# A second layer norm with channels on the partitions: mean and variance by matrix products, root by ScalarE, residual by TensorE

## The chip, the core and the metric

The kernel runs on one core of one Trainium2 chip. The metric is device time in microseconds, median of several executions. The engines are TensorE (PE in the profile), VectorE (DVE), ScalarE (ACT), GpSimd (POOL) and the DMA queue of SyncE (SP); each runs its own list of instructions in order, and they meet at semaphores.

## What is computed

```python
def reference(...):                       # x is (4, 1024, 256), float32
    mod = (silu(c) @ wmod).reshape(4, 6, 1, 256)
    sa, ca, ga, sb, cb, gb = (mod[:, i] for i in range(6))      # ga, gb kept away from zero
    h = layernorm(x) * (1 + ca) + sa
    x = x + ga * attn(h)
    h = layernorm(x) * (1 + cb) + sb
    x = x + gb * ffn(h)                   # per batch one of 8 experts; 256 -> 512 -> 256, gelu

def attn(h):
    r = h
    h = layer_norm(h, norm_w, norm_b)     # the "second norm of the input side"
    xs, res = split(h @ in_proj_w)        # 256 -> 512 and 512
    xs = silu(causal_conv4(xs) + conv_b)
    dr, B, C = split(xs @ x_proj_w)       # 128, 16, 16
    delta = softplus(dr @ dt_proj_w + dt_proj_b)
    y = selective_scan(xs, delta, -exp(A_log), B, C, D)         # 512 channels, 16 states
    return (y * silu(res)) @ out_proj_w + r
```

So in front of the scan each token goes through two norms one behind the other, and `x + ga * h` (called hx below) is kept for the residual of the attention part.

## The kernel before

The 4096 tokens are cut into eight sections of 512 (`NSEC`, `TL`); two sections make a batch. Work on a section falls in three parts. The **scan** of section S is a loop over its 16 states, a slot each. In a slot ScalarE makes four `exp(delta*A)` tiles of 128x512 (L686), GpSimd makes `h = du*B` in two instructions (L568), VectorE runs four `tensor_tensor_scan` over them (L951), TensorE turns the states to put the channels on the free axis (L1169), and VectorE adds three of the four token tiles into `y` (L961); the fourth goes over GpSimd (`z`, L577) and TensorE (L1177). The **input side** (`pre`) of a section k makes ready what its scan needs: norms, in_proj, conv, x_proj, delta. The **output side** (`post`) does out_proj, the third norm and the expert network of earlier tokens.

All three are laid on one grid by hand. A section has 64 positions, four to a slot; at each position an engine first runs its part of the scan (TensorE runs it last) and then the `pre` and `post` steps that tables name for that position. `PRE_POS` holds the steps of the input side for k = 2 to 7 (`FIRST_POS` for k = 1, `HEAD_POS` for k = 0, which runs ahead of the first scan): in section S a position of 0 or more belongs to k = S+1, a negative one, counted from the section's end, to k = S+2 where it is below zero. So `ln2a=-23` stands at position 41 of the section two ahead of its own. No scheduler moves anything.

What the steps of the input side do for one k: `ln1`, `ln1b` take the statistics of x (bn_stats, L935, L940); `ln1_rs` makes the root on GpSimd. `ln2a` and `ln2b` write `hm = (x-mean)*rs*(1+ca)+sa` on VectorE with tokens on the partitions (L1003, L1009); `ln2s`, `ln2sb` take the statistics of hm; `ln2_rs` its root on GpSimd (L592 to L597); `hn`, `hnb` normalise hm on ScalarE (L723). `hnT0`, `hnT1` turn it (L1232) and ScalarE applies norm_w and norm_b while it copies to `hnT` (L735). `in0` to `in3` and `res0` to `res3` are the products of in_proj (L1242). `hxm` and `hx` are `hm *= ga` and `x += hm` on GpSimd (L601, L605), and SP stores the result for the output side.

Two more things matter. The exp tiles go to two PSUM banks `pA` in turn, so ScalarE can be at most two tiles ahead of the scans. At position 41 ScalarE changes its table, runs two `silu` over 128x2048, in sections 2 to 7 also a `gelu` with a table change of its own, and changes back. To bridge this it first makes four exp tiles ahead (positions 42 to 45, `AHEAD = 42`) into the SBUF tiles `hn` and `hnT`, which are free then. And `x_of(1)` lies in `yg_s`, not in `x_t`.

## Time and profile before

| what | value |
|---|---|
| median of 3 runs | 1202.64 us (1194.78 to 1205.7) |
| the profiled execution | 1204.33 us, span of its instructions 1202.5 us |
| granted TensorE clock, mean over the span | 0.899 of 2.4 GHz |
| VectorE busy | 1033.0 us, 86% of the span |
| GpSimd busy | 940.5 us, 78% |
| TensorE matmuls | 930.7 us, 77% |
| ScalarE busy | 703.0 us, 58% |

The shares are means over a head of 65 us, eight sections and a tail of 73 us. Matmuls are pipelined, so TensorE's busy time counts their latencies, not its peak. The time outside the span is 1.8 us.

### The profile page before, as it was taken

The page shows a single profiled execution, that of the slowest core. Times are in us where ns is not written, and L with a number is a line of the kernel's source. Part 1 is how long each engine was busy: PE and PEld are TensorE (multiplying, and loading weights), DVE is VectorE, ACT ScalarE, POOL GpSimd, SP SyncE. Part 2 cuts the span into 40 slices and gives each one's busy share as a digit, 9 for nine tenths or more (in the row PEclk, how much of TensorE's full clock was granted, in tenths as well). Part 3 has the DMA queues.
Part 4 walks back from the last instruction along what each step waited for, and adds up shares of the span by engine and source line. Part 5 has one row for each costly group of instructions (what it writes and reads, how often), then busy time and mean ns, then how long its engine had stood idle before and what let it go on. Part 6 is the DMA issues. An engine that isn't in the chain of part 4 may idle for free.

```text
span 1202.5 us, 13986 instructions
## 1 busy us (share of the span) xinstructions
PE 930.7 (77%) x4280; PEld 625.0 (52%) x4280; DVE 1033.0 (86%) x1306; ACT 703.0 (58%) x1148; POOL 940.5 (78%) x578
## 2 busy tenths in 40 slices
PE   4857874797578796897789797997779786677778
PEld 1334433543454465654565455654665455565666
DVE  2578997999899989999899989999899989999710
ACT  1535575456655576466766567566866486457342
POOL 5078979997999589797988779797998789788200
PEclk8977987898789798998889988998899898989799
DMA  5022301220133302230132411320122412421011
GB/s 148 23 63 88 84 28 40 98 83 24 44 107 117 114 33 70 89 105 24 53 104 83 147 37 60 106 100 30 40 103 71 134 55 71 158 71 36 1 44 35
DMA packets 64827, 87.79 MB, mean 73 GB/s; under 512 B 15722, under 2 KB 52590, under 8 KB 63726
## 3 DMA queue, kind: packets, MB, share of 16 engines
q1 hardware_dynamic: 61570, 86.89, 22.4%
q8 instruction: 35, 0.57, 0.2%
q10 hardware_dynamic: 3184, 0.02, 0.2%
q14 instruction: 38, 0.31, 0.1%
HBM read 70.80 MB, written 16.09 MB: 72 GB/s over the span
## 4 chain that ended last, share of the span: by engine, by line
PE 32%; DVE 22%; POOL 19%; issue 18%; ACT 6%; DMA 1%; ACTq 1%; DVEq 0%; SPq 0%; POOLq 0%
POOL h L568 8%; DVE h L951 7%; DVE y L961 6%; PE pH L1169 5%; PE pq L1339 4%; POOL z L577 3%; PE pq L1326 3%; PE pp L1273 3%; DVE hm L1003 3%; POOL delta L610 3%; PE pp L1242 2%; PE pp L1255 2%; PE pY L1177 2%; POOL du L614 1%; PE pA L1326 1%
## 5 line engine op out<-in xcount | busy, mean ns | idle before, releaser
L568 POOL TENSOR_TENSOR h<-du,b_bc 128x1024 f32<-128x1024 f32 x256 | 604.7, 2376 | 99.0 <-PE pH L1169 58.2
L686 ACT ACTIVATE pA<-delta,A_c 128x512 f32<-128x512 f32 x484 | 332.4, 691 | 260.9 <-DVE h L951 259.2
L1169 PE MATMUL pH<-ident,h 128*128 128x128 f32 x1536 | 257.2, 298 | 102.5 <-DVE y L961 74.9
L951 DVE TENSOR_TENSOR_SCAN h<-pA,carry,h 128x512 f32<-128x512 f32 x244 | 306.7, 1271 | 15.1 <-ACT pA L686 14.9
L951 DVE TENSOR_TENSOR_SCAN h<-pA,h 128x512 f32<-128x512 f32 x240 | 288.0, 1211 | 34.4 <-ACT pA L686 27.9
L961 DVE SCALAR_TENSOR_TENSOR y<-pH,C_t,y 128x512 f32<-128x512 f32 x384 | 279.9, 729 | 22.6 <-PE pH L1169 21.9
L1169 PEld LDWEIGHTS pH<-ident,h 128*128 128x128 f32 x1536 | 197.3, 153 | 185.6 <-DVE y L961 117.0
L577 POOL TENSOR_TENSOR z<-h,c_bc 128x512 f32<-128x512 f32 x128 | 169.3, 1322 | 15.0 <-DVE h L951 15.0
L1242 PE MATMUL pp<-hnT,w_in 128*128 128x512 f32 x248 | 126.3, 607 | 7.7 <-ACT y L822 3.7
L1177 PE MATMUL pY<-ident,z 128*128 128x128 f32 x512 | 87.7, 299 | 42.8 <-POOL z L577 42.7
L1255 PE MATMUL pp<-xpre,diag_w 128*128 128x512 f32 x224 | 111.5, 611 | 0.0
L1177 PEld LDWEIGHTS pY<-ident,z 128*128 128x128 f32 x512 | 68.1, 154 | 83.3 <-POOL z L577 56.5
L1273 PE MATMUL pp<-xs,w_x 128*128 128x512 f32 (+1 forms) x120 | 70.8, 734 | 21.9 <-ACT xs L778 21.9
L1326 PE MATMUL pq<-h2T,w 128*128 128x256 f32 x192 | 57.2, 432 | 17.8 <-DMA b_c<-in_L_ffn_b 6.3
L1339 PE MATMUL pq<-g,w 128*128 128x256 f32 x192 | 55.4, 418 | 2.1 <-ACT g L839 2.1
L1326 PEld LDWEIGHTS pq<-h2T,w 128*128 128x128 f32 x192 | 38.8, 216 | 33.4 <-issue 12.5
L1242 PEld LDWEIGHTS pp<-hnT,w_in 128*128 128x128 f32 x248 | 40.8, 195 | 23.5 <-issue 13.1
L1273 PEld LDWEIGHTS pp<-xs,w_x 128*128 128x128 f32 (+1 forms) x120 | 21.7, 197 | 56.3 <-issue 54.5
L1255 PEld LDWEIGHTS pp<-xpre,diag_w 128*128 128x128 f32 x224 | 38.6, 197 | 23.2 <-issue 23.2
L1381 PE MATMUL pq<-w_out,yg_c 128*128 128x256 f32 x176 | 45.6, 387 | 3.7 <-DVE x L1078 3.7
L1339 PEld LDWEIGHTS pq<-g,w 128*128 128x128 f32 x192 | 35.9, 204 | 18.0 <-issue 11.1
L592 POOL TENSOR_TENSOR rs_p<-mv_p,eps_c 128x4 f32<-128x4 f32 x8 | 6.7, 840 | 48.2 <-DVE mv_p L940 48.2
(214 smaller groups left out, 1264.1 us busy)
## 6 DMA issues: line engine op xcount, KB each, us to landing
b_bc<-brow_d SPq DMA_DIRECT2D x64, 512.0 KB, 3.7
c_bc<-crow_d SPq DMA_DIRECT2D x64, 128.0 KB, 4.0
yg_d<-yg_s SPq DMA_DIRECT2D x7, 1024.0 KB, 4.2
yg_c<-yg_d SPq DMA_DIRECT2D x12, 512.0 KB, 5.8
w<-in_L_ffn_W SPq DMA_DIRECT2D x8, 512.0 KB, 3.9
x_t<-in_L_attn_x SPq DMA_DIRECT2D x7, 512.0 KB, 4.2
hx_d<-x_t SPq DMA_DIRECT2D x7, 512.0 KB, 2.9
hx_c<-hx_d SPq DMA_DIRECT2D x12, 256.0 KB, 5.9
```

Of the source, the lines that this page charges most:

```text
L568: gp.tensor_tensor(h[:, i % HB, two, :], du[:, S % 2, two, :], b_bc[:, i // 2 % 2, i % 2:i % 2 + 1, :].to_broadcast((P, 2, TL)), ALU.mult) ...
L577: gp.tensor_tensor(z[:, j % ZB, :, :], h[:, j % HB, :, LA * P:], c_bc[:, j // 2 % 2, j % 2:j % 2 + 1, :].to_broadcast((P, KI, P)), ALU.mul ...
L686: nc.scalar.activation(exp_place(i, dt), delta[:, S % 2, dt, :], ACT.Exp, scale=A_c[:, dt, n:n + 1]).then_inc(s_dA, 1)
L951: nc.vector.tensor_tensor_scan(h[:, i % HB, dt, :], exp_place(i, dt), h[:, i % HB, dt, :], first, ALU.mult, ALU.add).then_inc(s_scan, 1)
L961: nc.vector.scalar_tensor_tensor(y[:, S % 2, lt, :], pH[(NV * j + lt) % 2][:, :], C_t[:, S % 2, lt, n:n + 1], y[:, S % 2, lt, :], ALU.mult ...
L1169: last = nc.tensor.transpose(pH[(NV * j + lt) % 2][:, dt * P:(dt + 1) * P], h[:, j % HB, dt, lt * P:(lt + 1) * P], ident[:, :])
L1177: last = nc.tensor.matmul(pY[:, dt * P:(dt + 1) * P], z[:, j % ZB, dt, :], ident[:, :], start=False, stop=(j % NS == NS - 1), is_transpose ...
L1242: last = nc.tensor.matmul(bank_of(k, name)[:, :], w_in[:, kd, part + kk * P:part + (kk + 1) * P], hnT[:, kd, :], start=(kd == 0), stop=(kd ...
L1255: last = nc.tensor.matmul(bank_of(k, name)[:, :], diag_w[:, kk, tap, :], xpre[:, kk, tap:tap + TL], start=(tap == 0), stop=(tap == KC - 1))
L1273: last = nc.tensor.matmul(bank_of(k, name)[0:rows, :], w_x[:, kk, cols], xs[:, kk, :], start=(kk == 0), stop=(kk == KI - 1))
L1326: last = nc.tensor.matmul(bk(step[:3])[:, (kk % 2) * CH:(kk % 2 + 1) * CH], w_1[:, kd, kk * P:(kk + 1) * P], w.h2T[:, kd, :], start=(kd == ...
L1339: last = nc.tensor.matmul(bk("down")[:, kd * CH:(kd + 1) * CH], w_2[:, kk, kd * P:(kd + 1) * P], w.g[:, kk, :], start=(kk == 0), stop=(kk ...
```

## The change

For k = 1 to 7 the modulated input no longer exists with tokens on the partitions. `xn` normalises x with the statistics of the first norm on ScalarE; `xnT0`, `xnT1` turn it; ScalarE applies 1+ca and sa as per-partition scale and bias while it copies to `hmT` (which lies in `hn`). `c0`, `c1` subtract the mean over the channels by a product with `I - 1/256` and `-1/256` (`mean_0`, `mean_n`); ScalarE squares the result from PSUM into `sq` (in `hm`) and copies it to `hnT`. `var` sums the squares by a product; ScalarE makes the root in place in PSUM as `exp(-0.5*ln(var+eps))`; `hnm` on VectorE multiplies `hnT` by norm_w and the root. norm_b is moved behind in_proj: `bin` makes `in_proj_w.T @ norm_b` once, and the copies of `in` and `res` add it. `hx0`, `hx1` make `x + ga*h` by products with `diag_g` and the identity into PSUM, and ScalarE copies it over x. The steps `ln1_rs`, `ln2a`, `ln2b`, `ln2s`, `ln2sb`, `hn`, `hxm` and `hx` on GpSimd and VectorE remain for k = 0 alone. Only two exp tiles are made ahead into SBUF; the next two go to `pA` and wait for scans 40 and 41. The statistics of k = 1 move into the head, at its position 9. Four small DMAs bring the modulation as columns (`pre_col`), three broadcasts of `pre_row` go.

```diff
--- before.py
+++ after.py
...
@@ -31,9 +31,10 @@
 
 
 PRE_POS = dict(
-    ln1=-29, ln1b=-28, ln1_rs=-26, ln2a=-23, ln2b=-23, ln2s=-22, ln2sb=-22, ln2_rs=-19, hn=-6, hnb=-4, hxm=21, hx=25, move=8,
-    hnT0=10, hnT0_out=11, hnT1=11, hnT1_out=12,
-    in0=12, in0b=13, in0_out=14, in1=14, in1b=15, in1_out=16, in2=16, in2b=17, in2_out=18, in3=18, in3b=19, in3_out=20,
+    ln1=-23, ln1b=-23, ln2_rs=-20, xn=-8, xnb=-7, move=8, dg=-44,
+    xnT0=-6, xnT0_out=-5, xnT1=-5, xnT1_out=-4, c0=-3, c0b=-3, c0_out=-2, c1=-2, c1b=-2, c1_out=-1,
+    hx0=10, hx0_out=11, var=10, varb=11, var_out=12, hx1=12, hx1_out=13, hx=14, hnm=14,
+    in0=14, in0b=15, in0_out=16, in1=15, in1b=16, in1_out=17, in2=17, in2b=18, in2_out=19, in3=18, in3b=19, in3_out=20,
...
-FIRST_POS = dict(PRE_POS, ln1=0, ln1b=1, ln1_rs=3, ln2a=4, ln2b=5, ln2s=6, ln2sb=7, ln2_rs=8, hn=9, hnb=10, hxm=11,
-                 hx=13)
+FIRST_POS = dict(
+    PRE_POS, ln1=-55, ln1b=-55, ln2_rs=-52, xn=1, xnb=3, bin=4, bin_out=5, dg=6, xnT0=8, xnT0_out=9, xnT1=9, xnT1_out=10,
...
-            if S == NSEC - 1 or not 0 <= e < 4:
+            if S == NSEC - 1 or not 0 <= e < 2:
                 return pA[dt % 2][:, :]
-            return (hn if e < 2 else hnT)[:, :, :].rearrange("p a c -> p (a c)")[:, e % 2 * TL:(e % 2 + 1) * TL]
+            return hn[:, :, :].rearrange("p a c -> p (a c)")[:, e * TL:(e + 1) * TL]
...
+            for b in range(NB):
+                sp.dma_start(pre_col[:, b, :], mods_d[b, 0:3 * D].rearrange("(n p) -> p n", p=P)).then_inc(s_pcol, 16)
...
                 if step == "hx":
-                    sp.wait_ge(s_hx, k + 1)
+                    sp.wait_ge(s_hx, 1) if k == 0 else sp.wait_ge(s_ppf, emptied(k, "hx1"))
                     sp.dma_start(hx_d[k * TL:(k + 1) * TL, :].rearrange("(j p) d -> p j d", p=P), x_of(k)).then_inc(s_hxd, 16)
-                    if k + 1 < NSEC and (k + 1) % 2 == 0:
-                        b = (k + 1) // 2
-                        sp.dma_start(pre_row[:, :], mods_d[b:b + 1, 0:3 * D].to_broadcast((P, 3 * D))).then_inc(s_prow, 16)
...
                 if step == "ln1_rs":
-                    wait(gp, s_hn, 2 * k)
-                    gp.wait_ge(s_pst, 2 * k + 1)
+                    gp.wait_ge(s_pst, 1)
                     gp.tensor_tensor(rs_p[:, 0, :], mv_p[:, :, 1], eps_c[:, :], ALU.add).then_inc(s_prs, 1)
-                    gp.wait_ge(s_prs, 2 * k + 1)
+                    gp.wait_ge(s_prs, 1)
                     gp.tensor_tensor(rs_p[:, 1, :], rs_p[:, 0, :], mhalf[:, :], ALU.pow).then_inc(s_prs, 1)
                 if step == "ln2_rs":
 
-                    gp.wait_ge(s_pst, 2 * k + 2)
-                    gp.wait_ge(s_prs, 2 * k + 2)
+                    gp.wait_ge(s_pst, k + 2)
+                    gp.wait_ge(s_hn, 2) if k == 1 else wait(gp, s_xn, 2 * (k - 1))
+                    if k == 0:
+                        gp.wait_ge(s_prs, 2)
                     wait(gp, s_nrm, 4 * k)
...
-                if step == "hx":
-                    gp.wait_ge(s_hxm, k + 1)
+                if step == "hx" and k == 0:
...
                 if S == NSEC - 1 or not 0 <= e < 4:
                     wait(act, s_scan, KI * i + dt - 1)
+                elif e < 2:
+                    act.wait_ge(s_pp, filled(S + 1, "hx1"))
                 else:
-                    act.wait_ge(s_pp, filled(S + 1, "hnT1" if e < 2 else "res3"))
+                    act.wait_ge(s_scan, KI * i + dt - 3)
...
+                if step in ("xn", "xnb"):
+                    if step == "xn":
+                        act.wait_ge(s_nrm, 4 * k + 4)
+                        if k > 1:
+                            act.wait_ge(s_sq, 2 * (k - 1))
+                            act.wait_ge(s_pp, filled(k - 1, "var"))
+                    for j in (0, 1) if step == "xn" else (2, 3):
+                        last = nc.scalar.activation(xn_of(k)[:, j, :], x_of(k)[:, j, :], ACT.Identity,
+                                                    scale=rs_p[:, 1, j:j + 1], bias=rs_p[:, 3, j:j + 1])
+                    last.then_inc(s_xn, 1)
+                if step in ("xnT0_out", "xnT1_out"):
+                    kk = int(step[3])
+                    act.wait_ge(s_pp, filled(k, b))
+                    act.wait_ge(s_pp, filled(k - 1, "dt3"))
+                    act.wait_ge(s_brow, 32 * k)
+                    if k == 1:
+                        act.wait_ge(s_pcol, 16 * NB)
+                    nc.scalar.activation(hmT[:, kk, :], bank_of(k, b)[:, :], ACT.Identity, scale=pre_col[:, k // 2, kk:kk + 1],
+                                         bias=pre_col[:, k // 2, KD + kk:KD + kk + 1]).then_inc(s_ppf, 1)
+                if step in ("c0_out", "c1_out"):
+
+                    kk = int(step[1])
+                    act.wait_ge(s_pp, filled(k, b))
+                    act.wait_ge(s_pp, filled(k - 1, "res3"))
+                    if k == 1:
+                        act.wait_ge(s_hx, 1)
+                    nc.scalar.activation(sq[:, kk, :], bank_of(k, b)[:, :], ACT.Square).then_inc(s_sq, 1)
+                    nc.scalar.copy(hnT[:, kk, :], bank_of(k, b)[:, :]).then_inc(s_ppf, 1)
+                if step == "var_out":
+
+                    into = bank_of(k, b)[:, :]
+                    act.wait_ge(s_pp, filled(k, b))
+                    nc.scalar.activation(into, into, ACT.Ln, scale=-1.0, bias=eps_c[:, 0:1]).then_inc(s_lv, 1)
+                    act.wait_ge(s_lv, 2 * k - 1)
+                    nc.scalar.activation(into, into, ACT.Exp, scale=-0.5).then_inc(s_lv, 1)
+                if step in ("hx0_out", "hx1_out"):
+                    half = int(step[2])
+                    act.wait_ge(s_pp, filled(k, b))
+                    last = nc.scalar.copy(x_of(k)[:, 2 * half:2 * half + 2, :],
+                                          bank_of(k, b)[:, :].rearrange("p (j d) -> p j d", j=2))
+                    last.then_inc(s_ppf, 1)
+                if step == "dg" and (k == 1 or k % 2 == 0):
+                    if k == 1:
+                        act.wait_ge(s_pcol, 16 * NB)
+                    else:
+                        act.wait_ge(s_pp, filled(k - 1, "hx1"))
+                    for kk in range(KD):
+                        last = nc.scalar.activation(diag_g[:, kk, :], ident[:, :], ACT.Identity,
+                                                    scale=pre_col[:, k // 2, 2 * KD + kk:2 * KD + kk + 1])
+                    last.then_inc(s_dg, 1)
...
+                        nc.scalar.activation(sres[:, k % 2, kk, :], bank_of(k, b)[:, :], ACT.Identity,
+                                             bias=bin_c[:, KI + kk:KI + kk + 1]).then_inc(s_ppf, 1)
...
+                if step == "hnm":
+
+                    dve.wait_ge(s_lv, 2 * k)
+                    dve.wait_ge(s_ppf, emptied(k, "hx1"))
+                    for kk in range(KD):
+                        last = nc.vector.scalar_tensor_tensor(hnT[:, kk, :], hnT[:, kk, :], nw_c[:, kk:kk + 1],
+                                                              bank_of(k, "var")[:, :], ALU.mult, ALU.mult)
+                    last.then_inc(s_ppf, 1)
...
+                if step == "bin":
+
+                    pe.wait_ge(s_modv, 1)
+                    pe.wait_ge(s_col, 48)
+                    pe.wait_ge(s_wt, 16 * 5)
+                    for kk in range(2 * KI):
+                        for kd in range(KD):
+                            last = nc.tensor.matmul(pq[:, kk:kk + 1], w_in[:, kd, kk * P:(kk + 1) * P], nb_c[:, kd:kd + 1],
+                                                    start=(kd == 0), stop=(kd == KD - 1))
+                    last.then_inc(s_bin, 1)
+                if step in ("xnT0", "xnT1"):
+                    kk = int(step[3])
+                    pe.wait_ge(s_xn, 2 * k)
+                    into = fill(step)
+                    for j in range(JT):
+                        last = nc.tensor.transpose(into[:, j * P:(j + 1) * P], xn_of(k)[:, j, kk * P:(kk + 1) * P], ident[:, :])
+                    last.then_inc(s_pp, 1)
+                if step in ("c0", "c0b", "c1", "c1b"):
+
+                    kk, kd = int(step[1]), 1 if step[-1] == "b" else 0
+                    if kd == 0:
+                        fill(step)
+                        pe.wait_ge(s_ppf, emptied(k, "xnT1"))
+                        pe.wait_ge(s_mean, 2)
+                    last = nc.tensor.matmul(bank_of(k, step[:2])[:, :], (mean_0 if kd == kk else mean_n)[:, :], hmT[:, kd, :],
+                                            start=(kd == 0), stop=(kd == KD - 1))
+                    if kd == KD - 1:
+                        last.then_inc(s_pp, 1)
+                if step in ("var", "varb"):
+
+                    kd = 1 if step == "varb" else 0
+                    if kd == 0:
+                        fill(step)
+                        pe.wait_ge(s_sq, 2 * k)
+                    last = nc.tensor.matmul(bank_of(k, "var")[:, :], mean_n[:, :], sq[:, kd, :], start=(kd == 0),
+                                            stop=(kd == KD - 1))
+                    if kd == KD - 1:
+                        last.then_inc(s_pp, 1)
+                if step in ("hx0", "hx1"):
+
+                    half = int(step[2])
+                    into = fill(step)[:, :]
+                    wait(pe, s_gt, JT * (k - 1))
+                    pe.wait_ge(s_dg, k // 2 + 1)
+                    for j in range(2):
+                        for kk in range(KD):
+                            tok = slice((2 * half + j) * P, (2 * half + j + 1) * P)
+                            nc.tensor.matmul(into[:, j * D + kk * P:j * D + (kk + 1) * P], hmT[:, kk, tok], diag_g[:, kk, :],
+                                             start=(j == 0 and kk == 0), stop=False, skip_group_check=True)
+                    last = nc.tensor.matmul(into, ident[:, :], x_of(k)[:, 2 * half:2 * half + 2, :], start=False, stop=True,
+                                            skip_group_check=True)
                     last.then_inc(s_pp, 1)
                 if step in IN_STEPS:
...
-                        pe.wait_ge(s_ppf, emptied(k, "hnT1"))
+                        pe.wait_ge(s_ppf, emptied(k, "hnT1" if k == 0 else "var"))
...
```

Between positions 41 and 47 of section 3, on VectorE: `hm` is the modulated input, `st_p` and `mv_p` its statistics. Before:

```order
L951 SCALAR_TENSOR_TENSOR h<-pA1,carry,h 128x512
L961 SCALAR_TENSOR_TENSOR y<-pH1,C_t,y 128x512
L1003 SCALAR_TENSOR_TENSOR hm<-x_t,mv_p,pre_row 128x256 x4
L1009 SCALAR_TENSOR_TENSOR hm<-hm,rs_p,pre_row 128x256 x4
L951 SCALAR_TENSOR_TENSOR h<-hn,carry,h 128x512
L961 SCALAR_TENSOR_TENSOR y<-pH0,C_t,y 128x512
L935 BN_STATS st_p<-hm 128x6 x4
L940 BN_AGGR mv_p<-st_p 128x2 x4
L951 SCALAR_TENSOR_TENSOR h<-hn,carry,h 128x512
```

And in the changed kernel, at the same place:

```order
L1036 SCALAR_TENSOR_TENSOR h<-pA1,carry,h 128x512
L1046 SCALAR_TENSOR_TENSOR y<-pH1,C_t,y 128x512
L1020 BN_STATS st_p<-x_t 128x6 x4
L1025 BN_AGGR mv_p<-st_p 128x2 x4
L1036 SCALAR_TENSOR_TENSOR h<-hn,carry,h 128x512
L1046 SCALAR_TENSOR_TENSOR y<-pH0,C_t,y 128x512
L1036 SCALAR_TENSOR_TENSOR h<-hn,carry,h 128x512
```

The instructions on hm and its statistics are gone from between the scans, and the statistics of x, which stood at positions 35 and 36, stand here.

ScalarE at the same place, before (L686 is the exp; L778, L781 the silus; L839 the gelu):

```order
L686 ACTIVATE pA1<-delta,A_c 128x512
L686 ACTIVATE hn<-delta,A_c 128x512 x2
L686 ACTIVATE hnT<-delta,A_c 128x512 x2
L778 ACT_TABLE_LOAD
L778 ACTIVATE xs<-xs 128x2048
L781 ACTIVATE sres<-sres 128x2048
L839 ACT_TABLE_LOAD
L839 ACTIVATE g<-g 128x1024
L675 ACT_TABLE_LOAD
L787 COPY hn<-pp0 128x512
L686 ACTIVATE pA0<-delta,A_c 128x512
```

In the changed kernel:

```order
L716 ACTIVATE pA1<-delta,A_c 128x512
L716 ACTIVATE hn<-delta,A_c 128x512 x2
L716 ACTIVATE pA0<-delta,A_c 128x512
L716 ACTIVATE pA1<-delta,A_c 128x512
L863 ACT_TABLE_LOAD
L863 ACTIVATE xs<-xs 128x2048
L866 ACTIVATE sres<-sres 128x2048
L924 ACT_TABLE_LOAD
L924 ACTIVATE g<-g 128x1024
L703 ACT_TABLE_LOAD
L872 COPY hn<-pp0 128x512
```

The third and fourth tile ahead now stand in pA, behind scans of VectorE.

TensorE at positions 12 to 15 of section 3, before (L1242 in_proj, L1354 and L1357 the residual product of the output side, L1177 and L1169 turns of the scan):

```order
L1242 MATMUL pp0<-hnT,w_in 128x512
L1177 MATMUL pY<-ident,z 128x128 x4
L1169 MATMUL pH0<-ident,h 128x128 x4
L1242 MATMUL pp0<-hnT,w_in 128x512
L1354 MATMUL pq<-w_o,h2T 128x256 x2
L1357 MATMUL pq<-ident,r2T 128x128 x2
L1169 MATMUL pH1<-ident,h 128x128 x4
L1242 MATMUL pp1<-hnT,w_in 128x512
L1354 MATMUL pq<-w_o,h2T 128x256 x2
L1357 MATMUL pq<-ident,r2T 128x128 x2
L1169 MATMUL pH0<-ident,h 128x128 x4
```

In the changed kernel (L1370 and L1372 are `hx1`, L1383 in_proj):

```order
L1370 MATMUL pp0<-diag_g,hn 128x128 x4
L1372 MATMUL pp0<-x_t,ident 128x512
L1267 MATMUL pY<-ident,z 128x128 x4
L1259 MATMUL pH0<-ident,h 128x128 x4
L1495 MATMUL pq<-w_o,h2T 128x256 x2
L1498 MATMUL pq<-ident,r2T 128x128 x2
L1259 MATMUL pH1<-ident,h 128x128 x4
L1383 MATMUL pp1<-hnT,w_in 128x512
L1495 MATMUL pq<-w_o,h2T 128x256 x2
L1498 MATMUL pq<-ident,r2T 128x128 x2
L1259 MATMUL pH0<-ident,h 128x128 x4
```

in_proj begins two positions later, and behind its first product, which waits for `hnm`, stand the output side's product and the turn that VectorE's next add needs.

## Rows read from the trace of the kernel before

**Rows 1.** Windows by section: engine busy, PEclk, DMA share, GB/s (sections 0, 1, 3)

```profile
65.00:205.00 140.00, 95.28 (x385) 55.55 (x386) 123.66 (x157) 78.38 (x131) 123.25 (x71) 0.82 0.20 60
205.00:328.00 123.00, 89.88 (x408) 55.31 (x408) 119.79 (x143) 71.71 (x107) 113.64 (x61) 0.89 0.17 61
...
467.00:601.00 134.00, 111.43 (x534) 76.10 (x534) 125.59 (x154) 87.03 (x136) 116.04 (x70) 0.92 0.22 72
```

**Rows 2.** Waits: engine and line, waited for, us in total, times, longest

```profile
DVE h L951 <- ACT pA L686: 42.9, 51, 1.9
...
DVE xs L1023 <- ACT xpre L746: 11.2, 1, 11.2
...
POOL rs_p L592 <- DVE mv_p L940: 48.2, 8, 9.4
```

**Rows 3.** Timeline, VectorE, section 1: first scans of slots 7 and 8

```profile
254.27 2.45 DVE L951 TENSOR_TENSOR_SCAN h<-pA,carry,h 128x512 f32<-128x512 f32 x2
...
260.95 2.45 DVE L951 TENSOR_TENSOR_SCAN h<-pA,carry,h 128x512 f32<-128x512 f32 x2
```

**Rows 4.** Timeline, VectorE, section 3, positions 41 to 46

```profile
546.14 1.28 DVE L951 TENSOR_TENSOR_SCAN h<-pA,carry,h 128x512 f32<-128x512 f32 x1 [0.19 <-ACT pA L686]
...
547.98 5.20 DVE L1003 SCALAR_TENSOR_TENSOR hm<-x_t,mv_p,pre_row 128x256 f32<-128x256 f32 x4
...
554.81 1.28 DVE L951 TENSOR_TENSOR_SCAN h<-hn,carry,h 128x512 f32<-128x512 f32 x1
...
556.65 1.40 DVE L935 BATCH_NORM_STATS2 st_p<-hm 128x6 f32<-128x256 f32 x4
...
558.37 1.25 DVE L951 TENSOR_TENSOR_SCAN h<-hn,carry,h 128x512 f32<-128x512 f32 x1
...
563.20 1.27 DVE L951 TENSOR_TENSOR_SCAN h<-pA,carry,h 128x512 f32<-128x512 f32 x1
```

**Rows 5.** Timeline, ScalarE, section 3, from position 41

```profile
548.59 1.28 ACT L778 ACT_TABLE_LOAD   x1
...
555.99 1.28 ACT L675 ACT_TABLE_LOAD   x1
559.72 0.59 ACT L787 COPY hn<-pp 128x512 f32<-128x512 f32 x1 [2.45 <-DVE h L951]
```

**Rows 6.** Groups: line engine op, out<-in | busy, mean ns | idle before

```profile
L568 POOL TENSOR_TENSOR h<-du,b_bc 128x1024 f32<-128x1024 f32 x256 | 604.7, 2376 | 99.0 <-PE pH L1169 58.2
L686 ACT ACTIVATE pA<-delta,A_c 128x512 f32<-128x512 f32 x484 | 332.4, 691 | 260.9 <-DVE h L951 259.2
...
L961 DVE SCALAR_TENSOR_TENSOR y<-pH,C_t,y 128x512 f32<-128x512 f32 x384 | 279.9, 729 | 22.6 <-PE pH L1169 21.9
```

**Rows 7.** Timeline, VectorE, section 6, positions 42 and 46

```profile
960.29 2.96 DVE L951 TENSOR_TENSOR_SCAN h<-hn,h 128x512 f32<-128x512 f32 x1
...
972.70 1.21 DVE L951 TENSOR_TENSOR_SCAN h<-pA,h 128x512 f32<-128x512 f32 x1
```

**Rows 8.** Timeline, VectorE, section 0: norm of k = 1, first scan of slot 5

```profile
78.12 6.84 DVE L1003 SCALAR_TENSOR_TENSOR hm<-yg_s,mv_p,pre_row 128x256 f32<-128x256 f32 x4 [5.36 <-POOL rs_p L586]
...
116.25 2.33 DVE L951 TENSOR_TENSOR_SCAN h<-pA,h 128x512 f32<-128x512 f32 x2
```

**Rows 9.** Timeline, GpSimd, section 0

```profile
74.45 2.36 POOL L605 TENSOR_TENSOR x_t<-x_t,hm 128x1024 f32<-128x1024 f32 x1
...
80.36 1.44 POOL L577 TENSOR_TENSOR z<-h,c_bc 128x512 f32<-128x512 f32 x1
```

**Rows 10.** Timeline, TensorE, section 3, positions 13 and 14

```profile
495.23 1.03 PE L1354 MATMUL pq<-w_o,h2T 128*128 128x256 f32 x4
...
496.75 1.02 PE L1242 MATMUL pp<-hnT,w_in 128*128 128x512 f32 x2
```

**Rows 11.** Timeline, ScalarE, section 3, positions 61 to 63 (one of two pairs)

```profile
597.59 1.00 ACT L867 ACTIVATE h2T<-pq,post_col 128x256 f32<-128x256 f32 x2
```

**Rows 12.** DMA issues: out<-in, queue, op xcount, KB each, median us to landing

```profile
post_col<-mods_d SPq DMA_DIRECT2D x4, 4.0 KB, 5.8
```

79 lines of the change are left out of this document (51 added, 28 removed).

## The prediction

> **What bounds the kernel now.** I read the windows by section first. In each of them VectorE is the busiest engine, 119.8 of 123 us in section 1 and 125.6 of 134 in section 3, with GpSimd next and TensorE's clock mostly at its upper level [rows 1]. In section 1 VectorE's instructions stand without a gap for long stretches: a slot of the scan takes 6.68 us, which is four scans and three adds and nothing else [rows 3]. So in sections 1 to 6 a microsecond taken from VectorE is a microsecond of the section, as long as what it waited for or was waited for by is not late instead. The waits say who that could be: VectorE waited 42.9 us for ScalarE's exp tiles in 51 pieces, none over 1.9 us, and GpSimd waited 48.2 us for the statistics of hm [rows 2]. The second of these costs nothing where VectorE is the bound; it only shows that GpSimd has slack exactly where the norm stands. Section 0 is another case: of its 140 us GpSimd is busy 123.3 [rows 1], and the norm of k = 1 sits between the two engines there.
>
> **What leaves VectorE.** Read position 41 of section 3 [rows 4]: from the first instruction on hm at 547.98 to the next scan at 554.81 are 6.83 us, from the statistics of hm at 556.65 to the next scan at 558.37 are 1.72 us. That is 8.55 us; the block stands in sections 0 to 5 (k = 2 to 7) with lengths that differ by a few tenths, so I take it six times: **-51.3 us**. The four instructions of L1003 alone took 5.20 us where four of L1009, of the same size, have 1.6 between 553.2 and 554.8. The statistics of x move from position 35 to 41 and cost the same there.
>
> **What is late next at position 41.** The norm of hm was also the cover for ScalarE's block of silu and gelu. With T0 for the end of scan 41 (547.42 by rows 4): in the changed kernel tile 45 must wait for T0, since it goes to `pA`. Then come this exp (0.69 [rows 6]), the block from its first table load to the end of its last (548.59 to 557.27, 8.68 us), the copy of dr (0.59 [rows 5]), tile 46 (0.69) and two hand-overs: T0 + 10.7. VectorE needed T0 + 15.8 to come to scan 46 at 563.20 [rows 4]; less 8.55 and plus 1.7 for the statistics of x it needs T0 + 9.0. So it waits 1.7 us in sections 3 and 5. In sections 2 and 4 a copy of an up bank lies inside the block (a pair like that of rows 11, 1.0 us): 2.7 us. In sections 0 and 1 there is no gelu (2.3 us less): no wait. Section 6 holds no norm of hm now, and its scans out of hn and hnT are long: 2.96 us instead of 1.28, and T0 to scan 46 takes some 13.1 us, T0 lying 0.65 before the row at 960.29 [rows 7]. Two of the four long ones go to `pA`, ScalarE's T0 + 11.7 becomes the bound, a gain of 1.4. Together 2x1.7 + 2x2.7 - 1.4 = **+7.4 us**.
>
> **hnm.** Two instructions of 128x512 with one operand in PSUM, as the add L961 (0.73, of which 0.07 overlap [rows 6]): 1.3 us for each of k = 2 to 7, **+7.9 us**; that of k = 1 is in the term on section 0. It waits for ScalarE's root and for the copy of hx1. The root (ln, exp) stands at position 12, the copy at 13, both behind exp tiles that are due earlier than position 14, so I take no wait. Bounds: 0 and 2 us each.
>
> **in_proj behind hnm.** TensorE is in order: at position 14 its `in0` waits for hnm, and behind it are queued a product of the output side and the turn for the add of position 15. After hnm it needs 0.43 for in0 (half of a pair of 1.02 less its latency) and 1.52 for what follows up to the next pair, 495.23 to 496.75 [rows 10], with latency 2.1 us; VectorE has a scan of 1.2 meanwhile. It waits 0.9 us in sections 2 to 6, little in 0 and 1: **+4.5 us**. Those who wait for `in0` itself are ScalarE's copies, in slack. Bounds: 0, since waits of this kind at positions 11 to 15 exist now and go with the old turns, and 2 us each if the clock is at its lower level.
>
> **More work for ScalarE.** Per section it gets two squares, two copies, ln and exp, two copies of hx and a bias in eight copies, about 6 us; it was idle over 40 us in a section [rows 1], so only the place counts. The narrowest is positions 61 to 64 in sections 2 to 6: four exp tiles (2.5), four new instructions of c0 and c1 (2.2 at 0.59 [rows 5], overlapped), and the output side's xh with the four copies behind it, three pairs of 1.0 [rows 11], make 7.8 us with rounding up, where a two-tile lead over VectorE gives a slot, 6.7 [rows 3]. I take 1.3 us a section with hand-overs: **+6.5 us**. Bounds: 0 and 3 each.
>
> **Section 0.** Today slot 5 starts at 116.25 [rows 8]. GpSimd is free of the first residual at 76.8 (74.45 + 2.36). Without the root of k = 1 it goes on with the products of slot 2, one at 79.2, a z of 1.3 (1.44 in the row [rows 9]) and the second at 82.8, at 2.35 each [rows 6]. VectorE ends slot 2 at 86.5, then takes two slots of 6.4 and 1.3 for hnm, and slot 6.4: slot 5 at 100.6. The wait of 5.36 and the long block of 6.84 [rows 8] are in what goes. `bin` loads 16 weights on TensorE at position 4 and ScalarE has dense work until position 20; I add 2 us. **-13.6 us**. The statistics of k = 1 lie in VectorE's 11.2 us of idle time in the head [rows 2]: free. If GpSimd's pace of 6.0 us a slot gives no lead, the gain is 9; with no added 2 it is 16.
>
> **The head.** Four DMAs of 768 single elements each go ahead of the B and C rows on SP's queue. A like one of 1024 lands after 5.8 us [rows 12], with much beside it. They are issued some 6 us before the rows: 0 to 3, I take **+1 us**.
>
> Removed from GpSimd are both instructions on hm and two small ones, 5.9 us a section, which leaves it 107.7 of 116 in section 1: not the bound. TensorE gets eight products of 512 columns at 0.43 and eight of 128, 4 us of issue time in a section of 116 or more. SP's store of hx moves from position 25 to 14, between the fetches of B rows at 13 and 21, and three broadcasts of `pre_row` behind it go; nobody waits for either sooner than now.
>
> **The sum.** -51.3 + 7.4 + 7.9 + 4.5 + 6.5 - 13.6 + 1 = -37.6. Against the profiled execution, 1204.33 (span 1202.5 and 1.8 around it), this gives 1166.7; that execution is 1.7 above the median of 1202.64, so I predict **1165 us**.
>
> **Where the skill speaks against it.** The scans of section 6 were long, 2.96 against 1.28, while their exp tile lay in SBUF and GpSimd ran [rows 7]; in section 3 GpSimd waited for the statistics and the same scan took 1.28 [rows 4]. The Trainium skill, "SBUF — State Buffer", section "SBUF: two separate sides", says that VectorE and GpSimd share one pair of ports as an exclusive lock, taken by a VectorE instruction with two SBUF inputs or by the GpSimd one, whoever starts first, while the other blocks. By that rule, the trace agrees: 1.28 alone, 2.96 beside a product.
>
> **Rival 1: the scans out of hn become long.** GpSimd no longer waits for hm's statistics, only for those of x, which end 1.7 us earlier in the list. If its products run at scans 42 and 43, each takes 1.6 us more: 3.1 in sections 0 and 1, and beyond the ScalarE wait 1.4 in 3 and 5, 0.4 in 2 and 4: 6.2 + 2.8 + 0.8 = 9.8, so **1175 us**. For it: section 6. Against: GpSimd still waits for VectorE there and has four small instructions of 2.5 us before its next product. Chance 0.17.
>
> **Rival 2: the new waits don't come.** The present ones between positions 11 and 15 vanish with the old turns, and ScalarE catches up. Then 4.5, 6.5 and 7.4 drop out: **1147 us**. For it: in section 3 ScalarE has idle time in all these stretches. Against: at 41 the arithmetic leaves no room. Chance 0.16.
>
> **Rival 3: ScalarE becomes the bound from 46 to 63.** The existing waits for exp tiles, 42.9 us, mostly lie there, with VectorE arriving earlier against the same list. At 3 us more a section over seven: **1186 us**. Chance 0.12.
>
> **Rival 4: slower.** The chain ScalarE's root, hnm, in_proj, turn at positions 12 to 15 breaks the pace. If VectorE waits 3 us for hnm, and TensorE, standing, falls to its lower clock, then its 10 us of issue time from position 10 to 19 (eight products of 0.43, five stretches of the output side and the turns) become up to 20. In sections 1 to 6 that is over 9 us each, 55 in all: **1220 us**. It decides from 5.4 us a section on (37.6 over seven), and from 7.1 the kernel is slower by over 1%. Against it: VectorE's waits for turns are short today and the clock of section 3 is 0.92 [rows 1], with more work for TensorE at exactly this place. Chance 0.06 for slower, 0.07 for a partial form that lands within 1% (about what a measurement can tell from no change; 1190.6 to 1214.7).
>
> **Numbers.** My forecast, 1157 to 1172, has 0.42; the rivals 0.17, 0.16, 0.12 and 0.13. Faster by over 1% is thus 0.87, within 1% 0.07, slower 0.06. The range that leaves two in ten out goes from a little below rival 2 to a little above rival 3: 1143 to 1188.
>
> **What the profile after would show.** Sections 1, 3 and 5 shorter by some 7, 4 and 4 us, 2 and 4 by 3, section 6 unchanged, slot 5 of section 0 at 100 to 103. At position 46 a wait of VectorE for an exp tile, under 3 us; the scans out of hn at 1.3, not 2.9; at position 15 a wait for TensorE under 1 us; hnm at 1.3 to 1.4 for the pair and unwaited. The forecast is wrong above all if the waits for ScalarE together rise far over 42.9 + 14, or if hnm itself waits.

## The result and the profile after

The changed kernel takes **1247.4 us** (median of 4, 1245.6 to 1248.4) against 1199.7 of the kernel before: a ratio of **1.039**, 95% interval 1.034 to 1.045. It is slower, where 1165 was forecast. VectorE did get its time back: it is busy 980.7 us, from 1033.0. TensorE took 995.4 from 930.7, and the span of the profiled execution grew from 1202.5 to 1246.1 (43.6 us).

Windows of the changed kernel for sections 0, 1 and 3 (columns as in [rows 1]):

```profile
65.00:195.00 130.00, 104.66 (x474) 63.15 (x475) 106.28 (x119) 85.81 (x148) 115.92 (x61) 0.92 0.19 62
195.00:324.00 129.00, 99.56 (x438) 60.56 (x438) 113.97 (x127) 75.75 (x116) 106.90 (x57) 0.88 0.17 58
469.00:613.00 144.00, 121.87 (x566) 81.45 (x565) 119.08 (x140) 91.62 (x144) 108.46 (x65) 0.92 0.18 61
```

Section 0 is shorter, 1 and 3 longer, and in section 3 TensorE is now the busiest engine. Its waits, against [rows 2]:

```profile
POOL h L595 <- PE pH L1259: 181.7, 53, 7.9
...
DVE y L1046 <- PE pH L1259: 104.2, 74, 4.7
...
ACT xpre L826 <- PE pp L1383: 76.0, 27, 7.9
DVE h L1036 <- ACT pA L716: 67.7, 73, 1.9
```

VectorE waits 104.2 us for the turns of y (21.9 before, [rows 6]) and 67.7 for exp tiles (42.9 before). Where in the section this is, the starts of the slots' first scans tell; summed over sections 1 to 5, us:

| slots | before | changed | |
|---|---|---|---|
| 0 to 2 | 115.5 | 121.3 | +5.8 |
| 3 and 4 | 73.6 | 110.4 | **+36.8** |
| 5 to 9 (statistics of x out: 5 x 1.7) | 200.7 | 191.1 | -9.6 |
| 10 and 11 (norm of hm out: 5 x 8.55; statistics of x in: 5 x 1.7) | 115.2 | 105.8 | -9.4 |
| 12 to 14 | 129.4 | 130.2 | +0.8 |
| 15 | 34.4 | 52.5 | **+18.1** |

Section 0 is 10 us shorter, section 6 is 10 longer, section 7 and the head change by 1 or less. So there are three places: slots 3 and 4; slots 10 and 11, where VectorE has 34 us less to do and 25 of them are given back; and slot 15.

**Slots 3 and 4.** `hnm` and in_proj's first product stand here. VectorE in section 3, positions 13 to 15, of the changed kernel:

```profile
500.19 1.40 DVE L1102 SCALAR_TENSOR_TENSOR hnT<-hnT,nw_c,pp 128x512 f32<-128x512 f32 x2
501.50 1.28 DVE L1036 TENSOR_TENSOR_SCAN h<-pA,carry,h 128x512 f32<-128x512 f32 x1
506.80 0.75 DVE L1046 SCALAR_TENSOR_TENSOR y<-pH,C_t,y 128x512 f32<-128x512 f32 x1 [4.03 <-PE pH L1259]
```

and TensorE there, where [rows 10] had 1.5 us from product to product:

```profile
498.25 0.60 PE L1259 MATMUL pH<-ident,h 128*128 128x128 f32 x4
501.73 2.05 PE L1383 MATMUL pp<-hnT,w_in 128*128 128x512 f32 x2 [2.88 <-DVE hnT L1102]
503.57 1.91 PE L1495 MATMUL pq<-w_o,h2T 128*128 128x256 f32 x4
505.28 0.63 PE L1498 MATMUL pq<-ident,r2T 128*128 128x128 f32 x2
505.70 1.06 PE L1259 MATMUL pH<-ident,h 128*128 128x128 f32 x4
```

hnm itself stands behind the add without a gap and takes 1.40. But TensorE, in order, stood 2.88 us for it, and then everything queued behind in_proj's first product ran at half speed: that product 2.05 us where its like takes 1.02, the turn 1.06 for 0.60. The windows of granted clock say the same (PEclk is the column before the last two):

```profile
488.80:498.80 10.00, 9.97 (x54) 7.44 (x54) 7.18 (x8) 5.63 (x10) 5.69 (x3) 1.00 0.57 198
501.70:506.30 4.60, 4.57 (x11) 3.10 (x12) 1.08 (x1) 0.00 (x0) 0.00 (x0) 0.50 0.28 96
```

1.00 ahead of the wait, 0.50 behind it: 2.4 and 1.2 GHz. The add of position 15 waits 4.03 us for that turn, where the kernel before waited 0.42 us, and the rest of in_proj's backlog holds the turns of slot 4 (VectorE waits 0.87, 0.22 and 1.08 us there).

**Slots 10 and 11.** Positions 41 to 47 of section 3, first VectorE, then TensorE and ScalarE; to be read beside [rows 4, 5]:

```profile
557.82 1.40 DVE L1020 BATCH_NORM_STATS2 st_p<-x_t 128x6 f32<-128x256 f32 x4
...
559.55 1.25 DVE L1036 TENSOR_TENSOR_SCAN h<-hn,carry,h 128x512 f32<-128x512 f32 x1
...
568.40 0.75 DVE L1046 SCALAR_TENSOR_TENSOR y<-pH,C_t,y 128x512 f32<-128x512 f32 x1 [2.76 <-PE pH L1259]
...
569.07 1.27 DVE L1036 TENSOR_TENSOR_SCAN h<-pA,carry,h 128x512 f32<-128x512 f32 x1
...
571.74 0.75 DVE L1046 SCALAR_TENSOR_TENSOR y<-pH,C_t,y 128x512 f32<-128x512 f32 x1 [1.39 <-PE pH L1259]
```

```profile
561.75 5.74 PE L1414 MATMUL pp<-xs,w_x 128*128 128x512 f32 x8 [3.14 <-ACT xs L863]
...
567.33 0.60 PE L1267 MATMUL pY<-ident,z 128*128 128x128 f32 x4
567.53 0.59 ACT L872 COPY hn<-pp 128x512 f32<-128x512 f32 x1 [0.45 <-PE pp L1414]
567.76 0.60 PE L1259 MATMUL pH<-ident,h 128*128 128x128 f32 x4
568.01 1.31 ACT L716 ACTIVATE pA<-delta,A_c 128x512 f32<-128x512 f32 x2
```

From scan 41 to scan 46 the kernel before took 17.1 us and this one 13.1 (555.98 to 569.07): 4.0 are left of 6.8, the 8.55 less the 1.7 of x's statistics. The turn for the add of position 45 stands behind dr, x_proj's first product; dr waited 3.14 us for silu and then ran mostly at the lower clock (0.51 from 561.75 to 566.0), 5.74 us in all. ScalarE's exp tile for scan 46 comes at 568.7, so it is nearly as late as TensorE is; it stands behind the copy of dr, which itself waited 0.45 us for dr. Two further waits of 1.39 behind bc's products follow at 46 and 47. In the kernel before dr stood and ran in the same way, while VectorE was busy with the norm of hm:

```profile
551.94 5.73 PE L1273 MATMUL pp<-xs,w_x 128*128 128x512 f32 x8 [3.16 <-ACT xs L778]
```

**Slot 15.** TensorE stands 3.33 us for z at 601.78 (3.74 us at this place in the kernel before). New are the centring products, which come at the lower clock ahead of a turn (0.52 from 603.5 to 607.0), and ScalarE's squares and copies, which stand ahead of the next exp tiles:

```profile
601.78 1.11 PE L1267 MATMUL pY<-ident,z 128*128 128x128 f32 x4 [3.33 <-POOL z L604]
...
603.54 1.91 PE L1347 MATMUL pp<-hn,mean 128*128 128x512 f32 x2
...
607.12 0.60 ACT L786 ACTIVATE hm<-pp 128x512 f32<-128x512 f32 x1 [2.46 <-PE pp L1347]
...
612.80 2.34 DVE L1036 TENSOR_TENSOR_SCAN h<-pA,h 128x512 f32<-128x512 f32 x2 [1.90 <-ACT pA L716]
```

### The profile page after: what moved, and what is told of

It is laid out like the page before. It is cut to its first block, busy times and chain, and to the rows that moved or that the text cites. A ratio compares the mean times of both kernels' runs of the same rounds, so it can differ in the third digit from the quotient of the medians.

```text
span 1246.1 us, 14477 instructions
## 1 busy us (share of the span) xinstructions
PE 995.4 (80%) x4536; PEld 662.3 (53%) x4536; DVE 980.7 (79%) x1208; ACT 736.2 (59%) x1213; POOL 892.9 (72%) x552
## 4 chain that ended last, share of the span: by engine, by line
PE 42%; issue 15%; POOL 15%; DVE 15%; ACT 10%; DMA 1%; ACTq 1%; DVEq 0%; SPq 0%; POOLq 0%
POOL h L595 8%; PE pp L1383 6%; PE pH L1259 6%; DVE h L1036 5%; PE pp L1414 5%; DVE y L1046 5%; PE pq L1480 4%; POOL delta L638 3%; PE pp L1347 3%; POOL z L604 2%; ACT pA L716 2%; PE pp L1396 2%; PE pY L1267 2%; PE pq L1467 2%; POOL du L642 1%
## 5 line engine op out<-in xcount | busy, mean ns | idle before, releaser
L716 ACT ACTIVATE pA<-delta,A_c 128x512 f32<-128x512 f32 x498 | 340.3, 691 | 183.0 <-DVE h L1036 181.1
L1046 DVE SCALAR_TENSOR_TENSOR y<-pH,C_t,y 128x512 f32<-128x512 f32 x384 | 281.4, 733 | 104.8 <-PE pH L1259 104.2
L1036 DVE TENSOR_TENSOR_SCAN h<-pA,carry,h 128x512 f32<-128x512 f32 x250 | 314.8, 1273 | 27.8 <-ACT pA L716 27.4
L1036 DVE TENSOR_TENSOR_SCAN h<-pA,h 128x512 f32<-128x512 f32 x248 | 298.0, 1213 | 41.9 <-ACT pA L716 40.3
L1259 PE MATMUL pH<-ident,h 128*128 128x128 f32 x1536 | 249.3, 291 | 78.0 <-DVE y L1046 55.8
L1259 PEld LDWEIGHTS pH<-ident,h 128*128 128x128 f32 x1536 | 192.6, 150 | 162.0 <-DVE y L1046 89.5
L604 POOL TENSOR_TENSOR z<-h,c_bc 128x512 f32<-128x512 f32 x128 | 163.1, 1274 | 22.6 <-DVE h L1036 22.6
L1383 PE MATMUL pp<-hnT,w_in 128*128 128x512 f32 x248 | 132.0, 644 | 26.6 <-DVE hnT L1102 23.4
L1396 PE MATMUL pp<-xpre,diag_w 128*128 128x512 f32 x224 | 107.6, 594 | 0.0
L1383 PEld LDWEIGHTS pp<-hnT,w_in 128*128 128x128 f32 x248 | 44.7, 207 | 52.2 <-DVE hnT L1102 24.8
L1467 PE MATMUL pq<-h2T,w 128*128 128x256 f32 x192 | 54.0, 412 | 21.9 <-issue 9.8
L826 ACT ACTIVATE xpre<-pp,bin_c 128x512 f32<-128x512 f32 x28 | 19.3, 688 | 76.0 <-PE pp L1383 76.0
```

Of the source, the lines that this page charges most:

```text
L604: gp.tensor_tensor(z[:, j % ZB, :, :], h[:, j % HB, :, LA * P:], c_bc[:, j // 2 % 2, j % 2:j % 2 + 1, :].to_broadcast((P, KI, P)), ALU.mul ...
L716: nc.scalar.activation(exp_place(i, dt), delta[:, S % 2, dt, :], ACT.Exp, scale=A_c[:, dt, n:n + 1]).then_inc(s_dA, 1)
L1036: nc.vector.tensor_tensor_scan(h[:, i % HB, dt, :], exp_place(i, dt), h[:, i % HB, dt, :], first, ALU.mult, ALU.add).then_inc(s_scan, 1)
L1046: nc.vector.scalar_tensor_tensor(y[:, S % 2, lt, :], pH[(NV * j + lt) % 2][:, :], C_t[:, S % 2, lt, n:n + 1], y[:, S % 2, lt, :], ALU.mult ...
L1259: last = nc.tensor.transpose(pH[(NV * j + lt) % 2][:, dt * P:(dt + 1) * P], h[:, j % HB, dt, lt * P:(lt + 1) * P], ident[:, :])
L1383: last = nc.tensor.matmul(bank_of(k, name)[:, :], w_in[:, kd, part + kk * P:part + (kk + 1) * P], hnT[:, kd, :], start=(kd == 0), stop=(kd ...
```

## The experiments

Ratios are against the kernel before, with their 95% intervals; the changed kernel's is 1.039. The kernel before was measured again with each group of runs, at 1199.7 to 1202.9 us, so a difference of under 3 us between runs of different groups says nothing. "Slots 3+4" and the like are of section 3, from the starts of their first scans, 16.2 and 23.9 in the kernel before and the changed one; slots 10+11 there 23.0 and 22.3, slot 15 6.7 and 10.3.

**The hand-over, taken away.** Edit (in ScalarE's var_out, and hnm's loop removed):

```diff
-  nc.scalar.activation(into, into, ACT.Ln, scale=-1.0, bias=eps_c[:, 0:1]).then_inc(s_lv, 1)
-  nc.scalar.activation(into, into, ACT.Exp, scale=-0.5).then_inc(s_lv, 1)
+  nc.scalar.copy(lv_c[:, :], into[:, 0:1]).then_inc(s_ppf, 1)
-  last = nc.vector.scalar_tensor_tensor(hnT[:, kk, :], hnT[:, kk, :], nw_c[:, kk:kk + 1], ...)
```

> The changed kernel without its second root: ScalarE's Ln and Exp of the variance and VectorE's two multiplications of hnT (positions 12 to 14) are left out, so hnT stays the centred rows and in_proj waits for ScalarE's copies alone; the output is not the norm's. Theory A (the hand-over root, hnm, in_proj holds the in-order TensorE, and the turn behind in_proj at position 14 comes late): slots 3 and 4 of a section go back by 7 to 8 us in sections 1 to 6, so 1247 becomes 1195 to 1210, hnm's own 1.4 us a section in it. Rival B (TensorE simply has more to do and runs more of it at the lower clock): only hnm's own time goes, 1235 to 1240.

Measured 1210.9 us, ratio 1.006 (1.004 to 1.009), 0.9 above theory A's range and far from rival B's. Slots 3+4 fell to 17.7, and the add of position 15 waits for nothing. So theory A holds and rival B (more work alone) does not: all of the variance's and the residual's products are still there. The same stretch as above, TensorE of this run:

```profile
481.87 1.02 PE L1377 MATMUL pp<-hnT,w_in 128*128 128x512 f32 x2
482.73 1.03 PE L1489 MATMUL pq<-w_o,h2T 128*128 128x256 f32 x4
```

**The order around it.**

```diff
-    in0=14, in0b=15, in0_out=16, in1=15, in1b=16, in1_out=17, in2=17,
+    in0=15, in0b=15, in0_out=16, in1=16, in1b=16, in1_out=17, in2=17,
```

> The changed kernel with in_proj's first product moved from position 14 to 15, behind the turn of position 14 and where no turn follows until position 16 (in0 and in0b at 15, in1 at 16); nothing is left out. Theory A: the turn no longer stands behind a product that waits for hnT; TensorE stands as long, but nobody waits, and 5 to 7 us a section come back: 1205 to 1215. Rival B: no turn is nearer, 1243 to 1250. Rival C (the root and hnm themselves are late, so that in0 holds the next turn instead): 1230 to 1243.

Measured 1237.0, ratio 1.027 (1.024 to 1.030): 10 us, in the range of rival C. Slots 3+4 of section 3 fell to 19.3, but in sections 1 and 2 hardly at all (from 19.7 and 20.6 to 19.3 and 20.2). In section 2 in_proj's products now hold what follows: four of them took 5.37 us, and scan 17 and the add of position 17 waited 1.51 and 1.65 us.

**The turn behind dr.**

```diff
-    dr=43, drb=44, dr_out=45, bc=45, bcb=46, bc_out=47, dt0=47, ... du1=56,
+    dr=46, drb=47, dr_out=48, bc=48, bcb=49, bc_out=50, dt0=50, ... du1=59,
```

> The changed kernel with x_proj and all behind it (dr, bc, dt, ct, softplus, delta, du, yd) three positions later, so that dr's products, which wait for ScalarE's silu, do not stand ahead of the turns of positions 44 and 45; nothing is left out. Theory A2 (what VectorE saves at position 41 is given back because the turn stands behind dr): the waits at positions 45 to 47, 5.5 us in section 3, go, and 3 to 5 us a section come back: 1220 to 1230. Rival D (ScalarE's block of silu and gelu is the limit at these positions): the wait only changes its name, 1243 to 1250. Rival E (the tail of the chain, du, now comes late for the next section's first products): 1255 or more.

Measured 1250.3, ratio 1.039 (1.036 to 1.041): nothing gained, where theory A2 had 1220 to 1230. Slots 10+11 fell to 19.3, and slots 12 to 14 rose from 26.8 to 31.7: what was gained in the one place went again in the next. Both moves together:

> Both moves together, in_proj's first product at position 15 and x_proj's chain three positions later; nothing is left out. If the two losses are separate places: the two gains add up, 1180 to 1195, below the kernel before by 0.5 to 1.5 percent. If one uses the other's slack (TensorE's queue as a whole): less than the sum, 1200 to 1215.

Measured 1239.3, ratio 1.030 (1.027 to 1.033), no more than the first alone and above both forecasts. A narrower form of the second keeps the tail of the chain nearly in place:

```diff
-    dr=43, drb=44, dr_out=45, bc=45, bcb=46, bc_out=47, dt0=47, ... du1=56,
+    dr=43, drb=45, dr_out=46, bc=47, bcb=47, bc_out=48, dt0=48, ... du1=57,
```

> The changed kernel with only the second half of dr moved behind the turn of position 44, from 44 to 45, and bc put at position 47, where no turn stands behind it; what follows is one position later; nothing is left out. Theory A2 in its narrow form (products right ahead of the turns at 44 to 47): the waits at 45, 46 and 47 fall from 2.8, 1.4 and 1.4 us to under 1 each; 2 to 4 us a section, 1225 to 1237. Rival D (ScalarE's block ends at the same time, so scan 46 comes no earlier than its exp tile): under 1 us a section, 1241 to 1250.

Measured 1236.1, ratio 1.028 (1.021 to 1.036). Slots 10+11 took 18.7; the waits at 45, 46 and 47 were 1.03, 0.60 and none. Of the 3.6 us gained there in section 3, 2.5 went again in slots 12 to 14 (29.3).

**The norm taken out of the kernel before.** For k = 2 to 7 its instructions shrink to 8 columns of one row block:

```diff
-                    for j in range(JT):
-                        last = nc.vector.scalar_tensor_tensor(hm[:, j, :], ...)
+                    for j in range(JT if k < 2 else 1):
+                        C = D if k < 2 else 8
+                        last = nc.vector.scalar_tensor_tensor(hm[:, j, 0:C], ...)
```

> The kernel before, with VectorE's norm of hm (both multiplications and its statistics) left out for k = 2 to 7 but for instructions of 8 columns; nothing is added, and the output of sections 2 to 7 is not the norm's. It measures the first two terms of the prediction alone (less 51.3 us of VectorE's work, plus the wait at position 46). The prediction's view: -51.3 + 7.4, so 1155 to 1163. Theory A2 (at positions 41 to 49 TensorE's queue, with the turn behind dr, and ScalarE's block of silu and gelu are nearly as late as VectorE, so that the saved time comes back as waits in the same two slots): 2 to 4 us a section are left, 1180 to 1192, and slot 11 is 3 us or more longer than in the kernel before.

Measured 1188.6, ratio 0.988 (0.982 to 0.995), which is 14 us less than the kernel before. This run was to be the prediction's first term by itself, but not all of it went: VectorE's busy time fell by 30 us (1033.0 to 1003.1) and not by 51, as the two small instructions left in the block still took 3.9 us. So 14 of 30 us were gained. Slot 11 of section 3 took 10.8 for 7.5. VectorE, in that run:

```profile
539.19 1.62 DVE L1004 SCALAR_TENSOR_TENSOR hm<-x_t,mv_p,pre_row 128x8 f32<-128x8 f32 x1
540.85 2.28 DVE L1011 SCALAR_TENSOR_TENSOR hm<-hm,rs_p,pre_row 128x8 f32<-128x8 f32 x1
...
550.50 0.75 DVE L961 SCALAR_TENSOR_TENSOR y<-pH,C_t,y 128x512 f32<-128x512 f32 x1 [1.02 <-PE pH L1176]
```

The add at 550.50 waits for its turn although VectorE still lost 3.9 us to two instructions of 8 columns (more of them at the end of this text), and the next two adds wait 1.39 us each, as in the changed kernel. So no new work is needed to lose about half of the gain: TensorE's dr and bc behind silu were the next in line all along.

**The centring, and the root, elsewhere.** First the centring products alone:

```diff
-    xn=-8, xnb=-7; xnT0=-6 ... c0=-3, c0b=-3, c0_out=-2, c1=-2, c1b=-2, c1_out=-1,
+    xn=-11, xnb=-10; xnT0=-8 ... c0=-6, c0b=-5, c0_out=-4, c1=-5, c1b=-4, c1_out=-3,
```

> The changed kernel with the rows' first norm, their transposes and the centring products two to three positions earlier (xn -11, xnT0 -8, c0 -6, c1 -5 with copies at -4 and -3), away from the output side's xh and its four copies at 61 to 64; nothing is left out. Theory T3 (the centring at the section's end makes slot 15 longer: TensorE's products ahead of a turn, ScalarE's squares and copies ahead of the next exp tiles): 2 to 3.5 us in each of sections 1 to 5, 1231 to 1238. Rival (positions 56 to 60 are as full, since softplus and du end there): 1244 to 1252.

Measured 1234.5, ratio 1.027 (1.018 to 1.035); slot 15 is back at 6.7. Its executions lie far apart, 1228.4 to 1242.4, and over sections 1 to 5 slot 15 gave back 20 us of which slots 0 to 2 and 12 to 14 took 14. Then the variance, its root and hnm too, ahead of the positions where in_proj needs them (`var` before `hx0` in the banks' order; the steps of k = 1 move in the same way):

```diff
-    hx0=10, hx0_out=11, var=10, varb=11, var_out=12, hx1=12, hx1_out=13, hx=14, hnm=14,
+    var=-3, varb=-2, var_out=-1, hnm=1, hx0=10, hx0_out=11, hx1=11, hx1_out=12, hx=14,
```

> The changed kernel with the variance, its root and hnm moved from positions 10 to 14 to the end of the section before (variance at -3, root at -1, hnm at 1), on top of the earlier centring of the run before it; in k = 1 the same order with hx behind hnm; nothing is left out. in_proj stays at 14 and finds hnT long written. Theory A: the hand-over is off TensorE's queue and slots 3 and 4 fall back as without the root, 5 to 6 us a section: 1205 to 1215 with the gain of the centring, 1212 to 1222 without. Rival (TensorE's own work at positions 10 to 19 is the loss, not the wait): 1235 to 1245. Rival (the root now delays exp tiles at the section's start by 1.5 to 2 us): 1218 to 1228.

Measured 1209.8, ratio 1.007 (1.003 to 1.010). Slots 3+4 took 17.6, as without any root, and the add of position 15 waits for nothing. The whole norm is computed here; only in_proj's first product no longer has to wait for it. That is worth 25 us (1234.5 to 1209.8), and 38 together with the centring.

**Both places, and the residual.**

> The two moves that gained most, together: variance, root and hnm at the end of the section before, and dr split around the turn of position 44 with bc at 47; nothing is left out. The two places are 30 positions apart, so their gains (37 and 11 us) should add: 1195 to 1203, within 1 percent of the kernel before. Rival (one slack, used twice): 1204 to 1211.

Measured 1203.7, ratio 1.002 (1.000 to 1.004): 6 us more, where 11 would add, so the gains add up only in part. Then the residual's two banks behind res3:

```diff
-    hx0=10, hx0_out=11, hx1=11, hx1_out=12, hx=14,
+    hx0=27, hx0_out=28, hx1=28, hx1_out=29, hx=30,   (conv0=29, conv0b=29)
```

> The kernel of the run before it with the two residual banks hx0 and hx1 moved from positions 10 to 12 to positions 27 to 29, between res3 and conv0, and hx's store with them; nothing is left out. In the trace with the early root VectorE still waited 1.9 us for a turn at position 11 and 2.1 us for an exp tile at 13, where these 12 products and two copies stand. If they are the cause: 2 to 3.5 us a section, 1180 to 1192, faster than the kernel before by 1 to 2 percent. Rival (conv0 to conv3 and their copies move the wait to 29 to 40): 1193 to 1203.

Measured 1194.8, ratio 0.996 (0.993 to 0.999), in the rival's range. Slots 3+4 fell from 17.6 to 15.4, and over sections 1 to 5 slots 5 to 9 grew from 191 to 200, conv's part of the rival.

**The clock by itself.** In the changed kernel, ahead of TensorE's wait for hnT, and the same ahead of dr:

```diff
+                        if k > 0 and step == "in0":
+                            pe.wait_ge(s_ppf, emptied(k, "hx1"))
+                            for r in range(3):
+                                nc.tensor.matmul(bank_of(k, "in1")[:, :], w_in[:, 0, 0:P], w_in[:, 0, 0:TL], ...)
```

> The changed kernel with three extra products of 512 columns (weights by weights, 0.86 us of issue each, overwritten later) ahead of TensorE's wait for hnm at position 14 and three ahead of its wait for silu at position 43, so that it does not stand there; nothing is left out. It asks what the lower clock after standing costs, apart from the wait. If the clock is half of the loss: in_proj's pair after hnm takes 1.0 us instead of 2.1, dr's stretch 4 instead of 5.7, VectorE's waits at positions 15 and 45 fall by 1.5 us each, 1230 to 1237. If the wait alone counts: 1244 to 1250. If the extra work itself is in the way: over 1250.

Measured 1224.6, ratio 1.018 (1.014 to 1.022): **23 us gained by adding work**, more than the best of the forecasts. TensorE of this run, both places:

```profile
490.46 2.74 PE L1384 MATMUL pp<-w_in 128*128 128x512 f32 x6
493.51 1.10 PE L1388 MATMUL pp<-hnT,w_in 128*128 128x512 f32 x2 [0.30 <-DVE hnT L1102]
...
547.19 4.44 PE L1413 MATMUL pp<-w_in 128*128 128x512 f32 x6
551.46 3.60 PE L1422 MATMUL pp<-xs,w_x 128*128 128x512 f32 x8
```

in_proj's product took 1.10 for 2.05, dr 3.60 for 5.74, and the waits at positions 15 and 45 fell from 4.03 and 2.76 to 1.60 each. The granted clock was 1.00 from 493.5 to 497.5 and from 551.4 to 555.1, where it had been 0.50 and 0.51 behind the same waits. The wait for hnT still had to be waited, so what went is the price of the lower clock. On top of the moves, ahead of dr alone:

> The kernel with root early, dr split and hx later, and three extra products of 512 columns ahead of TensorE's wait for silu at position 43; nothing is left out. If the clock counts there: 0.5 to 1.5 us a section less than the same kernel without them. If ScalarE's block of silu and gelu is the bound by now: within 2 us of it.

Measured 1186.1, ratio 0.987 (0.984 to 0.990), 9 us better than without the products.

**Is it the change or the moves?** The kernel before got dr split and the three products:

> The kernel before with dr split around the turn of position 44, bc at 47 and three extra products of 512 columns ahead of TensorE's wait for silu at 43; nothing is left out, and the norm of hm stays on VectorE. There VectorE's own block covers the wait, so if the theory is right these moves are worth little without the change: 1194 to 1203. If they are worth as much as in the changed kernel (some 8 us from the extra products, 6 from the split): 1184 to 1190, and then the changed kernel's best version owes its lead to them.

Measured 1211.3, ratio 1.011 (1.008 to 1.013): slower than untouched and above both forecasts, slots 12 to 14 having grown from 26.8 to 29.2 with nothing gained in 10+11 (23.0). The same with the norm left out:

> The same two moves in the kernel before with the norm of hm left out for k = 2 to 7 (output of sections 2 to 7 not the norm's). If TensorE's queue took the saved time: 1160 to 1172. If ScalarE's block and its softplus are as late: 1178 to 1186, little below the 1188.6 without the moves.

Measured 1174.1, ratio 0.980 (0.977 to 0.984), 2 us above the first forecast. This is 26 us less than the untouched kernel of the same group (1199.9), while VectorE's busy time is some 30 us below it (1002.5 for 1033.0): nearly all of what left VectorE is now gained, against 14 of 30 with TensorE in the way. In this run's section 3 the adds of positions 45 to 47 wait for nothing. The same two moves cost 11 us with the norm in place, so between the two runs with them the difference is 37. Last, the first norm's scalings out of ScalarE's softplus stretch:

```diff
-    xn=-11, xnb=-10,
+    xn=-15, xnb=-14,
```

> The changed kernel with root early, dr split, hx later and extra products ahead of dr, and the four scalings of the first norm (xn) moved from positions 53 and 54, where they stand in ScalarE's softplus stretch, to 49 and 50; nothing is left out. If they delay the exp tiles there: slot 13 falls from 12.3 to about 10.3 and the time by 1 to 2 us a section, 1175 to 1181. If positions 49 and 50 are as full: 1184 to 1190.

Measured **1180.4**, ratio **0.986** (0.983 to 0.989), with all of the computation in it: the fastest complete kernel here, 1.4% below the kernel before and some 5% below the changed one (0.986 over 1.039). Slot 13 of section 3 fell from 12.3 to 10.3, as expected. Its waits for turns are down from 104.2 us, those for exp tiles are where they were (67.7):

```profile
DVE h L1036 <- ACT pA L716: 68.5, 62, 2.7
...
DVE y L1046 <- PE pH L1258: 40.2, 37, 4.0
```

## Why the prediction was wrong

**The step that failed** is "in_proj behind hnm: +4.5 us". Its size was wrong, and with it the choice between forecast and rival 4. Three things were in it. It priced in_proj's first product at 0.43 us, "half of a pair"; but the pair of records is one float32 product. Such a product takes 0.86 us of TensorE (starts at 481.87 and 482.73 in the run without the root). The Trainium skill, "FP8 and Floating Point Precision", section "TensorE Precision Notes", counts four passes for true FP32; 512 columns four times at 2.4 GHz would be 0.85, an estimate, and the trace agrees. It took the upper clock as the case and the lower as a bound, though the wait it had itself described is what brings the lower. And it counted the add of position 15 alone, not the backlog behind it. Without the hand-over 37 us come back (1247.4 to 1210.9), hnm's 8 among them: some 28 where 4.5 stood. ScalarE's two instructions for the root are in the 28 too; with the whole norm computed and only moved away from in_proj, 25 come back (1234.5 to 1209.8).

**The -51.3 us taken from VectorE** were right as busy time (1033.0 to 980.7) and wrong as a gain. The prediction looked for what is late next at position 41 and found ScalarE, at T0 + 10.7. Scan 46 came at T0 + 11.8 in section 3 (T0 is 557.25), by the turn behind dr, and the two adds behind it waited again. The norm had covered two engines, and only one was asked. In the kernel before by itself, a run that takes 30 us from VectorE gains 14; with dr's and bc's products moved and the clock kept up it gains 26.

**"+7.4" at position 46** had the right engine second: ScalarE's tile was ready at 568.7 (T0 + 11.4), 0.4 us ahead of the scan. Left out of its chain was that ScalarE's copy of dr waits for TensorE's dr, 0.45 us here. **"+7.9" for hnm** was right: 1.40 a pair, unwaited. **"+6.5" at 61 to 64** was too small: slot 15 grew by 18 us in sections 1 to 5, beyond its bound of 3 each, and the centring products at the lower clock stand there beside ScalarE's instructions; how much each costs, no run separates. It grew in section 0 too, and not in section 6, which has no such steps. **Section 6** was forecast unchanged and grew by 10: the hand-over is in it as in the others (slots 3 and 4 took 22.4 for 16.4). **-13.6 in section 0**: slot 5 starts at 104.2 from 116.3, so -12.1; this held. But the whole section became only 10 us shorter, with the norm of position 41 gone from it as well. **+1 for the head** didn't come: the first scan starts at 64.8 from 65.4. "Four us of issue time" for TensorE became 9.2 us of busy time a section (995.4 less 930.7, over seven); the same halved price is in it.

**The rivals.** Rival 4 was the mechanism, with 0.13 in all. It asked for 3 us of VectorE's waiting for hnm; VectorE never waited for that, TensorE did. Its price of 9 us a section was near: slots 3 and 4 alone lost 37 in five sections. Rival 1 did not happen: the scans out of hn took 1.25. Rival 2 did not; of rival 3 there is something, exp waits of 67.7 for 42.9.

What stays open: at scan 46 the turn and the exp tile are 0.4 us apart, and no run separates what TensorE and what ScalarE's block of silu and gelu cost at positions 41 to 47. Nor is it known what all 51 us would bring with TensorE out of the way, since the runs that leave the norm out take only 30 of them.

## What to carry to other kernels

When work leaves the busiest engine, ask every other in-order queue, not the next engine alone, what it was waiting for under that work's cover. When a step becomes a chain over three engines, put its last link where no due work stands behind the consumer, a whole stage ahead if the data allows; here that was worth 25 us with no instruction changed, and 38 with the centring moved too. When you price a run that leaves work out, look at how much of it the engine's busy time really lost. Count a TensorE wait twice: the time it stands, and what stands behind it at the lower clock.

## What the runs showed of the hardware

**Extra products ahead of a wait pay.** Three products whose result is thrown away, put ahead of two waits, made the changed kernel 23 us faster; ahead of one wait they made a later version 9 us faster. The Trainium skill, "TensorE: Matmul & The Clock Gate", section "Part 1: The HAM clock gate (the "warmup" mystery)", says that the array's clock is gated to half when the engine has been idle, and the traces agree: 1.00 ahead of the wait for hnT, 0.50 behind it. Its figure for the ramp, under 1% of a typical kernel, is given where it speaks of a kernel's first products; here the clock falls again and again (to 0.50, 0.51 and 0.52 at the three places of section 3 above), and keeping it up at two of these places was worth 1.8% (1247.4 to 1224.6). In the kernel before, where VectorE's own block lasts longer than dr, they bought nothing together with the split.

**An instruction of 8 columns can take 2.28 us.** The two of the run that leaves the norm out, at 539.19 and 540.85 above end at 540.81 and 543.13. GpSimd at that time:

```profile
538.45 4.66 POOL L568 TENSOR_TENSOR h<-du,b_bc 128x1024 f32<-128x1024 f32 x2
```

Two products that end at 540.8 and 543.1: each VectorE instruction lasted to the end of a product. The Trainium skill, "SBUF — State Buffer", section "SBUF: two separate sides", gives the rule (one pair of ports, held for the whole of an instruction by whichever engine starts first, if VectorE's has two inputs in SBUF and GpSimd's reads SBUF); the trace agrees. The 5.20 us of L1003's four instructions [rows 4] would be the same thing. So a smaller instruction does not always free the engine: this is why the two runs that leave the norm out took only 30 of its 51 us.
